# Spreading the sigmoid rows of the last two gates as high and low parts of the rounded type

### What does this kernel compute?

```python
# layer 0: attention over channels, then a 1x1 convolution
key_sm = softmax(v, axis=1); q_sm = softmax(v, axis=2)          # v: (B, C, N)
vq = einsum('bcn,bdn->bcd', v, q_sm)
out = gamma * einsum('bcn,bcd->bnd', key_sm, vq).reshape(B, C, H, W) + x
y = einsum('bchw,oc->bohw', out, conv_w) + conv_b
# layer 1: Haar transform, fusion, spatial gate, channel gate, projection, inverse Haar
fused = relu(bn_eval(conv1x1(concat(haar_dwt(y)), fusion_w, fusion_b), ...))   # (B, 256, 80, 80)
sp_in = concatenate([mean(fused, axis=1), max(fused, axis=1)], axis=1)
spatial_out = sigmoid(conv7x7(sp_in, sa_w)) * fused
ch_map = sigmoid(mlp(mean(spatial_out, (2, 3))) + mlp(max(spatial_out, (2, 3))))
projected = relu(bn_eval(conv1x1(ch_map * spatial_out, proj_w, proj_b), ...))
return haar_idwt(projected) + y
```

### Which lines change?

After the reciprocal, VectorE rounds the sigmoid rows to fp32r into partitions 0 to 15 of a new tile, sig_parts, and writes what the rounding left to partitions 32 to 47. A new selector, row_select, has a one at both places of a row, so that one fp32r matmul of 64 partitions adds the two parts. The other partitions of sig_parts are zero, written once at the start. The f32 matmul on 16 partitions goes away.

```diff
--- before.py
+++ after.py
@@ -49,6 +49,7 @@
 GPX = GROWS * W2
 
 WINDOW = 2 * GROWS
+LOW_AT = 32
 
 
 GATE_AT = {7: 0, 11: 1, 15: 2, S - 1: 3}
@@ -155,6 +156,8 @@
         mapsT = sb("mapsT", [2 * WINDOW, W2 + 2 * PAD])
         map_scale = sb("map_scale", [2 * WINDOW, 1])
         sig = sb("sig", [GROWS, W2])
+        sig_parts = sb("sig_parts", [2 * LOW_AT, W2], F32R)
+        row_select = sb("row_select", [2 * LOW_AT, GROWS], F32R)
         part_max = sb("part_max", [P, CT, MAXES])
         part_sum = sb("part_sum", [P, CT, SUMS])
         stats = sb("stats", [P, CT, 2])
@@ -300,6 +303,9 @@
         att_exp = sem("att_exp")
         att_steps = sem("att_steps")
         sig_ready = sem("sig_ready")
+        sig_hi_ready = sem("sig_hi_ready")
+        sig_lo_ready = sem("sig_lo_ready")
+        row_select_ready = sem("row_select_ready")
         sig_spread = sem("sig_spread")
         gated = sem("gated")
         summed = sem("summed")
@@ -592,6 +598,10 @@
 
             dve.tensor_tensor(select[:], ident[0:2 * GJ, 0:GJ], ident[0:2 * GJ, GJ:2 * GJ], ALU.add).then_inc(
                 select_ready, 1)
+
+            dve.tensor_scalar(sig_parts[:], ident[0:2 * LOW_AT, 0:W2], 0.0, None, ALU.mult).then_inc(row_select_ready, 1)
+            dve.tensor_tensor(row_select[:], ident[0:2 * LOW_AT, 0:GROWS], ident[0:2 * LOW_AT, LOW_AT:LOW_AT + GROWS],
+                              ALU.add).then_inc(row_select_ready, 1)
 
             dve.tensor_scalar(small[:, 0:2], col("bn1_v"), EPS, None, ALU.add).then_inc(var_ready, 1)
             dve.tensor_scalar(small[:, 2:10], col("bn2_v", 8), EPS, None, ALU.add).then_inc(var_ready, 1)
@@ -789,6 +799,15 @@
                 dve.tensor_scalar(sig[:], sig[:], 1.0, None, ALU.add).then_inc(att_steps, 1)
                 dve.wait_ge(att_steps, p + 1)
                 dve.reciprocal(sig[:], sig[:]).then_inc(sig_ready, 1)
+                if p >= SPREAD_GATE:
+                    n = p - SPREAD_GATE
+                    dve.wait_ge(sig_ready, p + 1)
+                    dve.wait_ge(row_select_ready, 2)
+                    dve.wait_ge(sig_spread, n * len(LAST_PARTS))
+                    hi, lo = (sig_parts[k * LOW_AT:k * LOW_AT + GROWS, :] for k in range(2))
+                    dve.tensor_copy(hi, sig[:]).then_inc(sig_hi_ready, 1)
+                    dve.wait_ge(sig_hi_ready, n + 1)
+                    dve.tensor_tensor(lo, sig[:], hi.bitcast(F32), ALU.subtract).then_inc(sig_lo_ready, 1)
 
             def gate(p, first=0, end=CT):
                 dve.wait_ge(sig_loaded[p], 16)
@@ -1485,7 +1504,8 @@
             pe.wait_ge(key_maxT_ready, 2)
             pe.wait_ge(vq_ready, CT)
             def spread_sig(p):
-                pe.wait_ge(sig_ready, p + 1)
+                pe.wait_ge(row_select_ready, 2)
+                pe.wait_ge(sig_lo_ready, p - SPREAD_GATE + 1)
                 for h in range(CT):
                     pe.wait_ge(attn_used[h], S * JC)
                 if p > SPREAD_GATE:
@@ -1493,7 +1513,7 @@
                 for n, (first, end) in enumerate(LAST_PARTS):
                     for r in range(first, end):
                         last = pe.matmul(sig_rows[p][n][:, (r - first) * W2:(r - first + 1) * W2],
-                                         ident[0:GROWS, r:r + 1].broadcast_to([GROWS, P]), sig[:],
+                                         row_select[:, r:r + 1].broadcast_to([2 * LOW_AT, P]), sig_parts[:],
                                          start=True, stop=True)
                     last.then_inc(sig_spread, 1)
 
```

### What does the profiler show before the change?

How to read it: one execution, slowest core, us unless ns; L and a number is a source line. 1 busy time by engine, 2 the same in 40 slices (tenths; PEclk the granted TensorE clock), 3 DMA queues, 4 the chain that set the end, 5 groups by cost and what they waited for, 6 DMA issues and landing times.

```text
span 751.5 us, 11807 instructions; the slowest of 8 cores (741.3 to 751.5 us)
## 1 busy us (share of the span) xinstructions
PE 698.0 (93%) x4587; PEld 660.4 (88%) x4587; DVE 564.2 (75%) x853; ACT 384.1 (51%) x520; POOL 440.2 (59%) x170
## 2 busy tenths in 40 slices
PE   1899999989988789999999999999999999999995
PEld 0678878879767689999999999999999999889995
DVE  6899997888999583747474766668674856569997
ACT  2243434344443545555556556655576464267664
POOL 1787988778898542636464555555553633006876
PEclk9988888887899989999999999999999999999998
DMA  8844334242442436565645475556545538244974
GB/s 235 265 143 138 98 116 140 72 139 72 139 140 71 142 136 214 141 211 140 210 140 184 128 209 160 157 175 186 184 133 174 174 141 252 87 152 146 346 288 202
DMA packets 70023, 123.60 MB, mean 164 GB/s; under 512 B 2688, under 2 KB 60688, under 8 KB 66640
## 3 DMA queue, kind: packets, MB, share of 16 engines
q1 hardware_dynamic: 69440, 120.86, 51.1%
q10 hardware_dynamic: 528, 1.98, 0.8%
HBM read 96.61 MB, written 26.23 MB: 163 GB/s over the span
## 4 chain that ended last, share of the span: by engine, by line
PE 80%; DVE 13%; DMA 2%; POOL 2%; issue 1%; ACT 1%; SPq 0%; DVEq 0%; ACTq 0%; POOLq 0%
PE psum L1402 56%; PE psum L1311 11%; DVE tile_max L625 6%; PE psum L1316 4%; PE psum L1455 2%; PE psum L1342 1%; DVE chan_max L636 1%; DMA load_ring<-in_x_keys 1%; PE psum L1271 1%; PE psum L1296 1%; PE psum L1495 1%; DMA early_rows<-in_x_rows 1%; POOL key_lo L985 1%; PE psum L1472 1%; DVE vqT L669 1%
## 5 line engine op out<-in xcount | busy, mean ns | idle before, releaser
L985 POOL TENSOR_TENSOR key_lo<-load_ring,key_hi 128x1024 fp32r<-128x1024 f32 (+1 forms) x57 | 109.2, 1935 | 169.3 <-ACT key_hi L1096 169.3
L1402 PE MATMUL psum<-vq_hi,key_hi 128*128 128x258 f32 x380 | 109.2, 287 | 1.1 <-ACT key_maxT L1060 1.1
L1402 PE MATMUL psum<-vq_hi,key_lo 128*128 128x258 f32 x380 | 108.6, 286 | 0.0
L1402 PE MATMUL psum<-vq_lo,key_hi 128*128 128x258 f32 x380 | 108.6, 286 | 0.0
L1402 PE MATMUL psum<-o_hi,g_hi 128*128 128x320 f32 x320 | 102.7, 321 | 0.0
L1402 PE MATMUL psum<-o_lo,g_hi 128*128 128x320 f32 x320 | 99.5, 311 | 0.0
L1402 PE MATMUL psum<-o_hi,g_lo 128*128 128x320 f32 x320 | 99.4, 310 | 0.0
L755 DVE RECIPROCAL attn_inv<-psum 128x2 f32<-128x2 f32 x100 | 17.1, 171 | 107.2 <-PE psum L1402 107.2
L991 POOL TENSOR_TENSOR o_lo<-out,o_hi 128x1280 fp32r<-128x1280 f32 x20 | 79.7, 3987 | 29.8 <-ACT o_hi L1104 29.8
L759 DVE SCALAR_TENSOR_TENSOR out<-psum,attn_inv,out 128x256 f32<-128x256 f32 x200 | 87.6, 480 | 3.7 <-DVE attn_inv L755 0.2
L698 DVE TENSOR_TENSOR load_ring<-load_ring,psum 128x1024 f32<-128x1024 f32 (+1 forms) x60 | 62.0, 1036 | 25.4 <-PE psum L1342 23.8
(11 more groups left out here) (202 smaller groups left out, 1944.1 us busy)
## 6 DMA issues: line engine op xcount, KB each, us to landing
out<-in_x_pos SPq DMA_DIRECT2D x20, 1280.0 KB, 7.5
load_ring<-in_x_keys SPq DMA_DIRECT2D x20, 1280.0 KB, 6.8
y_scratch<-y_out SPq DMA_DIRECT2D x20, 640.0 KB, 3.9
out<-result SPq DMA_DIRECT2D x19, 640.0 KB, 6.7
load_ring<-in_x_rows SPq DMA_DIRECT2D x8, 1280.0 KB, 6.4
late_rows<-in_x_rows SPq DMA_DIRECT2D x4, 1280.0 KB, 7.2
last_rows<-in_x_rows SPq DMA_DIRECT2D x4, 1280.0 KB, 6.3
load_ring<-y_scratch SPq DMA_DIRECT2D x4, 1280.0 KB, 10.9
```

Of the source, the lines that this page charges most:

```text
L985: pool.tensor_tensor(piece_of(by_place(key_lo_of(s)), n), piece_of(slot4(s % 2), n), piece_of(by_place(key_hi_of(s)), n).bitcast(F32), ALU ...
L1402: last = pe.matmul(dst, a, x, start=(n == 0), stop=(n == 3 * len(pairs_) - 1))
```

### What were the times without the change?

| | before |
|---|---|
| median of 3 runs (lowest to highest) | 747.81 us (747.68 to 754.96) |
| profiled execution, its own time | 753.59 us |
| profiled execution, span of the slowest core | 751.5 us |
| spans of the 8 cores | 741.3 to 751.5 us |
| mean granted TensorE clock, die 0 and die 1 | 0.960, 0.979 |
| TensorE busy | 698.0 us (93%) |
| VectorE busy | 564.2 us (75%) |
| ScalarE busy | 384.1 us (51%) |
| GpSimd busy | 440.2 us (59%) |

### What was predicted before the run?

The prediction took TensorE to bound the kernel where the change acts. It summed 1.5 us (first spread), 1.0 us (second) and 0.5 us (clock) to 3.0 us, giving 744.8 us, with a range of 742.8 to 746.8 us.

### What happened to the run time?

Run time went down by 0.81%.

| | before | after |
|---|---|---|
| median (lowest to highest) of 9 runs | 747.04 us (745.83 to 754.96) | 741.69 us (741.09 to 754.8) |
| ratio, with its 95% interval | 1 | 0.9919 (0.9895 to 0.9942) |
| profiled execution, its own time | 753.59 us | 741.09 us |
| span of the slowest core | 751.5 us | 739.0 us |
| spans of the 8 cores | 741.3 to 751.5 us | 735.4 to 739.0 us |

The change made the kernel faster by 5.35 us by the medians, by 6.05 us by the ratio. Some executions, of the kernel before and of the changed one alike, have a group of cores at a lower clock for a long while: cores 2 and 3 of the profile before are such (751.5 us, against 741.3 to 744.8 us on the other six), so sizes are taken from those six, and ratios and means over executions leave such executions out, though medians do not.

The account below looks back on a forecast made before the run.

Parts of the forecast that it names:

- clock term: Behind the first spread: a shorter, denser spread may keep TensorE's granted clock up; chance one in three, 0.5 us in the mean.
- One instruction per product, at 0.116 to 0.155 us; 1.5 us off the first spread: Both spreads: one instruction per product instead of two, 1.9 to 2.5 us a spread; the first, in gapless TensorE work, saves 1.5 us.
- Behind the second spread the gain is capped by VectorE's gating and statistics; 1.0 us in the mean: Second spread to channel gate: starts when VectorE's statistics land, 1.4 us earlier on core 2, 0.6 us on cores awaiting VectorE.
- VectorE's part: Behind the second spread: VectorE's gating can start when six rows are spread, so it moves up 0.5 to 0.7 us at most.
- The copy and the subtraction cost at most 0.2 us: VectorE behind the reciprocal: two new steps of 0.2 us each end near 660.8, before TensorE arrives at 661.1; at most 0.2 us.
- A denser spread keeps the clock up with one chance in three; 0.5 us in the mean: 24 products behind the first spread: core 0 took 1.5 us more than core 2 after its clock fell; keeping it up, 0.5 us.
- The base: The time of the kernel before from which the forecast started: 747.81 us, the median of three runs.

### Why the forecast of 3.0 us was about half of what came

TensorE spreads the 16 sigmoid rows of a gate to all 128 partitions, once ahead of 24 wide products of 320 columns (the first spread) and once ahead of 12 such products and the channel gate (the second). The main cause of the measured outcome is the halving of the instructions in both spreads, with the clock that this kept up. The gain is 5.35 us by the medians, and the traces place 4.8 us from the first spread on. With every product done twice, still of the rounded type and on 64 partitions, the kernel took 747.13 us beside 746.68 us, and all of the gain was gone.

The step of the forecast that failed is the size of its clock term: 0.5 us was put down for a clock that stays up, and the traces show 1.8 us. The steps one by one:

- **One instruction per product, at 0.116 to 0.155 us; 1.5 us off the first spread.** Right in kind and slightly low: 16 instructions took 1.91 us in place of 32 in 3.72 us, 0.119 us each, so 1.8 us came off. With the new spread for the first gate alone the kernel was 3.1 us faster by the ratio, clock included.
- **Behind the second spread the gain is capped by VectorE's gating and statistics; 1.0 us in the mean.** Right in kind, and close in the mean. From the second spread to the channel gate's first matmul it went from 6.6 to 5.5 us, and the chain of waits now runs through VectorE there. VectorE's part was put too low, though: it moves up by 0.9 us in place of 0.5 to 0.7 at most (6.39 us with a spread of the old length and no fall of the clock, 5.50 us after), because its second part no longer waits for rows either. The other 0.2 us is the clock that used to fall behind the second spread. With the second gate's new spread alone the kernel was 1.5 us faster by the ratio.
- **The copy and the subtraction cost at most 0.2 us.** Right: they took 0.19 and 0.23 us and were finished 0.3 us before TensorE was free.
- **A denser spread keeps the clock up with one chance in three; 0.5 us in the mean.** This is the term that was mis-sized. Behind the first spread the clock stayed up on 8 of 8 cores and gave back 1.5 us, and 0.3 us more came off after the channel gate's matmul, where its second product went from 1.01 to 0.60 us: 1.8 us in place of 0.5, not counting the 0.2 us behind the second spread. The forecast had the price of the fall right (1.5 us, from 5.27 us for 24 products which on another core took 3.73 us) and the chance too low. The reason given was wrong in part as well: it isn't that the new products are denser. The doubled products on 64 partitions and f32 products on 64 partitions (ratio 1.0008, no gain) both had the clock fall behind them, on 7 and 4 of 8 cores. What the change altered is that there is half as much of this work. With a 3.7 us first spread the clock fell behind it in 23 of 32 traces of a core, with a 1.9 us one in 0 of 16.
- **The base.** The forecast started at 747.81 us, the median of three runs; nine runs gave 747.04 us. That is 0.8 us of the distance to the forecast time.
- **What stays open.** In the two profiles the stretch ahead of the first spread was 0.9 us shorter on average after (635.2 against 636.1 us), with the same work but for the setup. Whole spans speak for scatter: over 33 executions before and 8 after, the mean span of a core fell by 4.7 us, which the 4.8 us of the other stretches already make up. It wasn't isolated. Nor is it known whether the clock answers to the number of such instructions or to the time that they take, as every kernel here changed both together.

A second theory fell behind this: that one unbroken stretch of narrow products lowers the clock, so that breaking it up would keep it. With the old first spread laid in small pieces between the 24 wide products, the clock fell on all 8 cores and the kernel took 753.99 us beside 746.62 us. With the doubled rounded products laid in the same way it fell on 5 of 8 cores and the ratio was 1.0067. What the clock looks at is thus not settled; what is shown is that half of such instructions kept it up behind the first spread on every core and that the full number, in a block or in pieces, mostly didn't.

### What carries over to other kernels?

When a stretch of small matmuls is shortened, price the wide products behind it too: compare their time on several cores and with the granted clock of the stretch, and if it is above their time elsewhere, count that difference as a term of its own. Here it was a third of the gain. Don't lay small matmuls among large ones to hide them without measuring: here that cost 5 and 7 us, while halving their number paid. And follow the chain of waits to see where another engine caps what is left.

### What did the runs show of the hardware?

- An 80-column product of the rounded type on 64 partitions took 0.119 us a piece in a row (0.115 us when each was done twice), an f32 one 0.232 us (two instructions), on 16 and on 64 partitions alike.
- The granted clock fell to its lower level while the view showed TensorE busy without a gap: after 3.7 us of 80-column products (23 of 32 traces of a core; 0 of 16 after 1.9 us), and in the mixtures of narrow and wide products.
- Going to and fro between 80-column and 320-column products costs time at the upper clock: three wide products took 0.64 us between narrow ones and 0.44 us in a row, with narrow products of f32 and of the rounded type alike. Why is open.
